# A macaron block of experts and linear attention on one Trainium2 core: the order of its beginning is changed

## Chip, core and metric

The kernel runs on one core of a Trainium2 chip. What counts is the time of one execution on the device in microseconds (us), lower is better. All times below are us unless ns is written.

## The reference

The input x has 2 batch rows of 2048 tokens of 128 values, all in fp32. Three sub-blocks are added to it one after the other:

```python
x = x + 0.5 * ffn(layernorm(x))     # 4 experts, each token takes the one with the largest gate logit
x = x + attn(layernorm(x))          # linear attention over one batch row
x = x + 0.5 * ffn(layernorm(x))     # the same experts again

def ffn(x):
    idx = argmax(softmax(x @ Wg + bg))                       # one of 4
    return gelu(x @ W1[idx] + b1[idx]) @ W2[idx] + b2[idx]   # 128 -> 512 -> 128
def attn(x):
    q, k, v = x @ Wq.T, x @ Wk.T, x @ Wv.T
    qp, kp = elu(q @ proj) + 1, elu(k @ proj) + 1            # 32 features
    return (qp @ (kp.T @ v)) / (qp.sum(-1) + 1e-8)
```

## The kernel before

**Phases, tiles and steps.** There are four phases: feed-forward 0 of row 0, feed-forward 0 of row 1, feed-forward 1 of row 0, feed-forward 1 of row 1. In each phase the 2048 tokens of a row are sorted by expert, so that 16 tiles of 128 tokens (T = 16) hold the tokens of one expert, or of two where experts meet. A phase has V = 19 steps, one for each pair of a tile and an expert that occurs in it; step s of the whole program is phase s // 19, v = s % 19. A step is `up` (L950: 4 fp32 matmuls, each two instructions, weights x tile into `U`), `gelu` (L1124, ACT), `down` (L960: 4 fp32 matmuls into `DN`), and `finish` (L718, DVE), which adds the masked result to the tile in `G`. `residual` (L706, DVE) adds the masked bias of a step ahead of time. `UP_LEAD` = 3: in the program `up(s + 3)` stands behind `down(s)`.

**How a tile gets in.** POOL gathers it by an indirect DMA (`gather`, L416) from a copy of the rows in DRAM, `rows0`, which holds each token's 128 values, its mean and its 1/std. Ahead of each gather but the first stands a pause, a memset of a scratch tile (`rested`, L409). DVE norms the tile into `xn` (`norm`, L697), TensorE transposes it into `TR` (`turn_in`, L941), ACT copies it (`copy_in`, L1119). `GROUPS` (L205) says which tiles are turned together: tiles 0 to 5 singly, the rest in pairs, and `GROUP_AT` at which step; a pair waits for the norms of both.

**Slabs.** The up-weights and the biases of the step's expert are copied inside SBUF by SP's DMA queue into one of 7 buffers (`copy_slab`, L329; 322 KB). The expert comes from a table `v_slab` that the routing makes (`need(rt["visit"])`). The first five slabs are asked for one by one behind the norms of tiles 1 to 3 (L342); behind them on SP stand the two stores of row 1's x into `rows0` (`store_x(1, .)`, L346), then slab 5 and the rest.

**Front.** SP loads row 0's x in four parts, W1, b2, stores row 0's x into `rows0`, loads row 1's x in two parts, then W2. For each row TensorE transposes x by four tiles (`front_turn`, L890), ACT copies that (`front_copy`), TensorE multiplies it with the gate weights (`front_gate`, L898). DVE takes the statistics (`front_stats`, L552; `front_variance`, L557) and POOL 1/std by a pow of 8 columns (`pow_front`, L391), two for a row. The routing is: `route_hot` (L613: logits x 1/std = `lgm`, then the one-hot choice), `counts` (TensorE, L917), `route_slots` (L636: each token's place, ends with `nslot` and `A1`), `route_hots` (L656, DVE: one-hot of the slot, `SL`, three of four groups for row 0, two for the others), `hots` (L1144, ACT: the other groups of `SL`, from `away`), `place_lanes` (L1139, ACT) and `place_tiles` (L458, POOL) for `AV`, `inverse` (TensorE, L923: 16 bf16 matmuls, which need `SL` and `AV`), `route_src` (L682: the indices of the gathers), `route_visits` (L662: the tables of experts).

**Order.** Every engine has its program written out by hand; an engine works in that order and waits at semaphores. TensorE: three idle matmuls (`busy`, L886, on `ident`), the fold of Wg, turns and gates of row 0, `fold`, `counts(0)`, turns and gates of the first half of row 1, `inverse(0)`, the other half, `busy(4)`, then `turn_in` and `up` of the first steps, then the loop. In the loop of phase 0 DVE does the routing of row 1, from `HOT0` = 4: `route_hot` behind `finish(4)`, `route_slots` one step later, `route_hots` two steps later, with ACT's `hots` and `place_lanes` there and in the next step; TensorE's `counts(1)` stands in step 5, `inverse(1)` in steps 7 and 8. Gathers of row 1 start in step `FIRST0` = 8. POOL's gathers 8 to 15 of row 0 stand in steps 0 to 7, each behind the `finish` of the step before, and row 1's two pows in steps 1 and 2.

Of the kernel before, what the change touches and what calls it, by code (L numbers as in the profile page):

```python
# [34 lines left out]
def build(nc, x, wq, wk, wv, proj, w1, b1, w2, b2, wg, bg, out):  # L35
# [3 lines left out]
    P = 128  # L39
# [4 lines left out]
    T = L // P  # L44
# [22 lines left out]
    with ExitStack() as ctx:  # L67
# [108 lines left out]
        s_fold, s_foldd, s_warm, s_av = sem("s_fold"), sem("s_foldd"), sem("s_warm"), sem("s_av")  # L176
# [6 lines left out]
        rt = stages("rt", "lgn lgm a1 hot cnt cb neg sl away sla inv tab visit src")  # L183
# [21 lines left out]
        GROUPS = ((0, 1), (1, 1), (2, 1), (3, 1), (4, 1), (5, 1), (6, 2), (8, 2), (10, 2), (12, 2), (14, 2))  # L205
        GROUP_AT = (-4, -3, -2, -1, 0, 1, 2, 4, 6, 8, 10)


        NORM_LATE = (-5, -4, -3, -2, -1, 0, 1, 1, 2, 3, 4, 5, 6, 7, 8, 9)
        NORM_EARLY = (-5, -4, -3, -2, -1, 0, 0, 1, 1, 2, 2, 3, 4, 5, 7, 9)  # L210

        def groups_of(ph, v):

            return ([(ph, j) for j, at in enumerate(GROUP_AT) if at == v] +
                    [(ph + 1, j) for j, at in enumerate(GROUP_AT) if at + V == v and ph + 1 < 2 * B])

        def group(ph, j):
            return ph * len(GROUPS) + j

        def group_of_tile(k):  # L220
            ph, t = divmod(k, T)
            return group(ph, max(j for j, (first, _) in enumerate(GROUPS) if first <= t))
# [47 lines left out]
        HOT0, HOT1 = 4, 8  # L270
# [14 lines left out]
        def _(eng):  # L285
# [16 lines left out]
            def store_stats(b, h):  # L302
                need(eng, ln0["rstd"], 2 * b + h)
# [38 lines left out]
            for s in range(SLAB_LEAD):  # L342
# [16 lines left out]
        def _(eng):  # L359
            eng.memset(ident[:, :], 0.0).then_inc(s_const, 1)  # L360
            eng.memset(below[:, :], -1.0).then_inc(s_const, 1)
            eng.memset(neghalf[:, :], -0.5).then_inc(s_const, 1)
            eng.memset(mean_w[:, :], 1.0 / P).then_inc(s_const, 1)
# [5 lines left out]
            eng.wait_ge(s_const, 8)  # L369
# [8 lines left out]
            eng.wait_ge(s_const, 11)  # L378
# [30 lines left out]
            def rested():  # L409
# [3 lines left out]
                if k:  # L413
                    eng.memset(rest[:, :], 0.0)  # L414

            def gather(f, b, t, second=False):  # L416
# [3 lines left out]
                else:  # L420
                    rested()
# [49 lines left out]
            EARLY0, NEXT0, NEXT1 = 8, V - FIRST0, 3 * (V - FIRST1) // 2  # L471
# [3 lines left out]
            pow_front(0, 0)  # L475
            pow_front(0, 1)
# [57 lines left out]
        def _(eng):  # L534
# [3 lines left out]
            eng.wait_ge(s_const, 18)  # L538
# [74 lines left out]
            def route_hot(f, b):  # L613
                ph = ph_of(f, b)
                if f == 0:
                    need(eng, fr["mm"], b * NG + NG - 1)
                    need(eng, ln0["rstd"], 2 * b + 1)
# [44 lines left out]
            def route_visits(f, b):  # L662
# [6 lines left out]
                did(eng.tensor_reduce(exf[:, :], ge[:, :, :].rearrange("p e v -> p v e"), AX.X, ALU.add))  # L669
# [568 lines left out]
```

## Time and profile before

| | |
|---|---|
| median of 3 runs | 251.26 us (250.5 to 252.76) |
| profiled execution | 251.77 us, span 249.6 us, mean granted clock 0.977 |
| PE, matmuls | busy 206.6 us (83%), 1696 instructions |
| DVE / ACT / POOL | busy 157.7 / 136.8 / 162.1 us |
| up matmuls, L956 | 85.3 us; down matmuls, L967: 83.8 us |
| chain that ended last | PE 51%, DMA 10%, issue 10%, DVE 9%, POOL 9%, ACT 7% |

The span runs from the first instruction to the last; the profiled execution's own time has 2.17 us more. The chain is followed back from the last instruction: at each step to what released it. The granted clock is TensorE's, 1.0 is its upper level and 0.5 its lower one; the profile knows it only from its first recorded change on, here at 13.1.

### The profile page before, as it was taken

To read this page: it belongs to the slowest core of one execution; us is meant where nothing else is said; L and a number is where in the kernel's file an instruction comes from. 1 tells how busy PE (TensorE), PEld (TensorE's weight loads), DVE (VectorE), ACT (ScalarE), POOL (GpSimd) and SP (SyncE) were. 2 spreads that over 40 slices of the span, in tenths; PEclk is the share of its full clock that TensorE was granted. 3 is DMA by queue.
4 is the path that set the end of the run, shared out by engine and by line. 5 is a ranking of instruction groups with operands and counts; after the bars stand their busy time and mean duration, and the time that the engine had idled before them with its cause. 6 is when DMAs were issued, how large, how long until landed. Compare 5 with 4: busy or idle time off the path is not lost.

```text
span 249.6 us, 6234 instructions
## 1 busy us (share of the span) xinstructions
PE 206.6 (83%) x1696; PEld 190.0 (76%) x1696; DVE 157.7 (63%) x638; ACT 136.8 (55%) x425; POOL 162.1 (65%) x219
## 2 busy tenths in 40 slices
PE   3977696879999898996899899895798396977992
PEld 3867595769999796886889788685787384867992
DVE  2958942696889894797788595686754124333432
ACT  1316174666665997344965878344774225465660
POOL 6414889765577582433078888188858788885675
PEclk9999989997999999999999999999999979999999
DMA  4996589845454542166109544047507634544311
GB/s 109 360 323 152 185 263 351 244 132 177 141 185 159 169 143 67 54 244 234 46 13 321 193 139 144 14 175 263 208 26 250 226 105 150 200 151 161 118 45 42
DMA packets 28454, 41.69 MB, mean 167 GB/s; under 512 B 7795, under 2 KB 14851, under 8 KB 28422
## 3 DMA queue, kind: packets, MB, share of 16 engines
q1 hardware_dynamic: 24448, 34.24, 39.1%
q0 software_dynamic: 3072, 6.82, 10.5%
q8 instruction: 16, 0.26, 0.5%
q10 hardware_dynamic: 902, 0.23, 0.4%
q14 instruction: 16, 0.13, 0.2%
HBM read 9.41 MB, written 6.82 MB: 65 GB/s over the span
## 4 chain that ended last, share of the span: by engine, by line
PE 51%; DMA 10%; issue 10%; DVE 9%; POOL 9%; ACT 7%; another core or an unknown queue 1%; DVEq 1%; SPq 1%; POOLq 0%; ACTq 0%
PE DN L967 20%; PE U L956 19%; DMA X<-in_L_attn_x_dram 6%; DMA G<-rows,src 4%; POOL G L428 4%; ACT hT L1128 3%; PE TR L947 3%; POOL rest L414 2%; PE S L1023 2%; ACT away L1150 2%; PE S L988 2%; DVE ST L794 1%; POOL MR L394 1%; DVE xn L703 1%; DVE G L727 1%
## 5 line engine op out<-in xcount | busy, mean ns | idle before, releaser
L1128 ACT ACTIVATE hT<-U,slab 128x128 f32<-128x128 f32 x304 | 86.4, 369 | 59.9 <-PE U L956 53.7
L956 PE MATMUL U<-hT_in,slab 128*128 (+1 forms) x608 | 85.3, 285 | 2.1 <-issue 1.4
L967 PE MATMUL DN<-W,hT 128*128 (+1 forms) x608 | 83.8, 282 | 0.0
L956 PEld LDWEIGHTS U<-hT_in,slab 128*128 128x128 f32 x608 | 76.5, 197 | 5.0 <-issue 4.1
L967 PEld LDWEIGHTS DN<-W,hT 128*128 128x128 f32 x608 | 75.3, 195 | 1.1 <-issue 0.8
L428 POOL DMA_INDIRECT G<-rows,src x64 | 63.0, 985 | 17.5 <-issue 11.4
L727 DVE SCALAR_TENSOR_TENSOR G<-DN,mask,G 128x128 f32 (+1 forms) x76 | 26.4, 348 | 45.7 <-PE DN L967 23.9
L414 POOL MEMSET rest<- 128x512 f32 x72 | 37.9, 526 | 10.4 <-DVE G L727 3.9
L440 POOL DMA_INDIRECT out_dram<-G x32 | 31.2, 975 | 8.1 <-issue 6.6
L703 DVE TENSOR_SCALAR xn<-G 128x128 f32<-128x128 f32 x64 | 25.6, 424 | 10.9 <-DMA G<-rows,src 7.9
L1122 ACT ACTIVATE hT_in<-TR 128x128 f32<-128x128 f32 (+1 forms) x44 | 14.6, 332 | 29.9 <-PE TR L947 17.8
L947 PE MATMUL TR<-ident,xn 128*128 128x128 f32 x64 | 15.6, 295 | 16.6 <-DVE xn L703 7.4
L715 DVE SCALAR_TENSOR_TENSOR G<-slab,mask,G 128x128 f32 (+1 forms) x60 | 21.6, 360 | 6.8 <-DVE G L727 3.1
L947 PEld LDWEIGHTS TR<-ident,xn 128*128 128x128 f32 x64 | 8.2, 144 | 20.0 <-issue 10.5
L404 POOL TENSOR_TENSOR G<-VE,neghalf 128x4 f32<-128x4 f32 x8 | 8.3, 1034 | 17.5 <-DVE VE L797 17.5
L399 POOL TENSOR_TENSOR RS<-VE,neghalf 128x4 f32<-128x4 f32 x8 | 8.4, 1046 | 13.9 <-DVE VE L739 13.8
L461 POOL TENSOR_TENSOR AV<-A,lane_f 128x256 bf16<-128x256 bf16 x4 | 2.8, 712 | 12.7 <-DVE A L653 8.4
L1117 ACT ACTIVATE xTs<-U 128x512 f32<-128x512 f32 x8 | 4.5, 594 | 10.4 <-PE U L895 10.4
L904 PE MATMUL S<-Wg,xTs 128*128 128x96 f32 x64 | 9.8, 314 | 0.5 <-ACT xTs L1117 0.5
L904 PEld LDWEIGHTS S<-Wg,xTs 128*128 128x128 f32 x64 | 9.5, 230 | 1.0 <-ACT xTs L1117 1.0
L1023 PE MATMUL S<-KV,QT 128*128 128x512 f32 x16 | 8.4, 606 | 2.0 <-DVE KV L784 2.0
L394 POOL TENSOR_TENSOR MR<-VE,neghalf 128x8 f32<-128x8 f32 x4 | 6.7, 1676 | 4.5 <-DVE VE L566 4.4
(159 smaller groups left out, 225.7 us busy)
## 6 DMA issues: line engine op xcount, KB each, us to landing
slab<-W SPq DMA_DIRECT2D x76, 322.0 KB
rows<-G SPq DMA_DIRECT2D x8, 288.0 KB, 2.1
rows<-X SPq DMA_DIRECT2D x4, 512.0 KB, 7.5
X<-in_L_attn_x_dram SPq DMA_DIRECT2D x4, 256.0 KB, 6.0
W<-in_L_ffn_W_dram SPq DMA_DIRECT2D x1, 1024.0 KB, 9.3
X<-in_L_attn_x_dram SPq DMA_DIRECT2D x2, 512.0 KB, 7.2
W<-in_L_ffn_W_dram SPq DMA_DIRECT2D x4, 256.0 KB, 4.7
G<-rows,src POOLq DMA_INDIRECT x64, 2.9
```

Source lines behind the costliest of these rows:

```text
L414: eng.memset(rest[:, :], 0.0)
L428: eng.indirect_dma_start(out=row(f, b, t, 0, RW), out_offset=None, in_=(rows0, rows1)[f][b], in_offset=bass.IndirectOffsetOnAxis(ap=src[f] ...
L440: eng.indirect_dma_start(out=out_rows, out_offset=bass.IndirectOffsetOnAxis(ap=index, axis=0), in_=row(1, b, t), in_offset=None, engine_se ...
L703: ffn["norm"].done(eng.tensor_scalar(xn[k % NXN][:, :], row(f, b, t), row(f, b, t, D, 1), row(f, b, t, D + 1, 1), ALU.subtract, ALU.mult))
L715: ffn["res"].done(eng.scalar_tensor_tensor(out=r, in0=slab[s % NSLAB][:, F + NC:SW], scalar=mask[f][b][:, v:v + 1], in1=r, op0=ALU.mult, o ...
L727: ffn["out"].done(eng.scalar_tensor_tensor(out=r, in0=DN[s % 2][:, 0:D], scalar=mask[f][b][:, v:v + 1], in1=r, op0=ALU.mult, op1=ALU.add))
L904: n = eng.matmul(S1[:, c:c + WG], xTs[k % 2][:, i * P:(i + 1) * P], Wg[:, :], start=True, stop=True)
L947: last = eng.transpose(TR[:, i * P:(i + 1) * P], xn[k % NXN][:, :], ident[:, :])
L956: i = eng.matmul(U[s % 3][:, c * P:(c + 1) * P], slab[s % NSLAB][:, c * P:(c + 1) * P], hT_in[ph % 2][:, bass.ds(v * P - expert_at[s], P)] ...
L967: i = eng.matmul(DN[s % 2][:, 0:D], hT[s % NHT][:, c * P:(c + 1) * P], W2[:, bass.ds(expert_at[s] + c * NE * D, D)], start=(c == 0 and not ...
L1122: ffn["xTs"].done(eng.activation(hT_in[ph % 2][:, first * P:(first + n) * P], TR[:, 0:n * P], ACT.Copy))
L1128: i = eng.activation(hT[s % NHT][:, c * P:(c + 1) * P], U[s % 3][:, c * P:(c + 1) * P], ACT.Gelu, bias=slab[s % NSLAB][:, F + c:F + c + 1])
```

## The change

TensorE's first idle matmuls work on `mean_w`, which POOL now fills first and which has a semaphore of its own; seven of them instead of three, and two more between the first two turns. Slab 0 is copied without the table, since tile 0 always begins with expert 0. `route_visits` is split: the expert of each step (`visit_experts`) is worked out ahead of `route_src`, the tables (`visit_tables`) behind it. Row 1's statistics on DVE give way to the norms of tiles 0 to 3, and the last four statistics and the second variance of row 1 go into steps 0 and 1. In phase 0 all 16 tiles are turned singly, each ahead of the `down` of its step, with a few idle matmuls between the first turns and ups. POOL issues all 16 gathers of row 0 one behind the other, and ahead of gathers 5 to 8 row 1's 1/std, in four pows of 4 columns, stand in for the pause. Row 1's routing moves by one step (`HOT0` = 5), and on ACT `place_lanes` stands ahead of `hots` in every routing.

```diff
         rt = stages("rt", "exf lgn lgm a1 hot cnt cb neg sl away sla inv tab visit src")
...
+        SINGLES, SINGLE_AT = [(t, 1) for t in range(T)], [t - 3 for t in range(T)]
+        PAIRS, PAIR_AT = [(t, 1) for t in range(6)] + [(t, 2) for t in range(6, T, 2)], [-4, -3, -2, -1, 0, 1, 2, 4, 6, 8, 10]
+        GROUPS, GROUP_AT = [SINGLES] + 3 * [PAIRS], [SINGLE_AT] + 3 * [PAIR_AT]
+        NORM_FIRST = (-5, -4, -3, -2, 0, 1, 2, 3, 4, 5, 6, 7, 8, 9, 10, 11)
...
-                return NORM_EARLY if p in (1, 2) else NORM_LATE
-            return ([(ph, t) for t in range(T) if at(ph)[t] == v and (ph, v) != (0, 0)] +
+                return (NORM_FIRST, NORM_EARLY, NORM_EARLY, NORM_LATE)[p]
+            return ([(ph, t) for t in range(T) if at(ph)[t] == v] +
...
-        HOT0, HOT1 = 4, 8
+        HOT0, HOT1 = 5, 8
...
@@ block.sync @@
             def copy_slab(s):
                 ph, v = divmod(s, V)
-                if v % CHUNK == 0:
+                if v % CHUNK == (s == 1):
                     need(eng, rt["visit"], ph)
+                    v -= v % CHUNK
...
             eng.wait_ge(s_foldd, 4)
-            for s in range(SLAB_LEAD):
+            eng.dma_start(slab[0][:, :], W1[:, 0:SW]).then_inc(s_slab[0], 16)
+            for s in range(1, SLAB_LEAD):
                 if s > 1:
                     need(eng, ffn["norm"], s - 1)
                 copy_slab(s)
...
@@ block.gpsimd @@
+            eng.memset(mean_w[:, :], 1.0 / P).then_inc(s_mean, 1)
             eng.memset(ident[:, :], 0.0).then_inc(s_const, 1)
...
-            def pow_front(b, h):
-                lo, hi = h * T // 2, (h + 1) * T // 2
-                need(eng, ln0["ve"], 2 * b + h)
+            def pow_front(b, lo, hi):
+                need(eng, ln0["ve"], 2 * b + lo // (T // 2))
...
-            def rested():
+            def rested(step=None):
                 k = next(count)
                 need(eng, issued, k - 1)
-                if k:
+                if step:
+                    step()
+                elif k:
                     eng.memset(rest[:, :], 0.0)
...
-            for t in range(EARLY0):
-                gather(0, 0, t)
+            for t in range(T):
+                q = (t - 5) * GS
+                gather(0, 0, t, step=functools.partial(pow_front, 1, q, q + GS) if 0 <= q < T else None)
             for v in range(V):
                 s = v
                 begun(s)
-                if v in (1, 2):
-                    pow_front(1, v - 1)
-                if v + EARLY0 < T:
-                    gather(0, 0, v + EARLY0, second=v in (1, 2))
...
@@ block.vector @@
             route_hots(0)
+            visit_experts(0)
             route_src(0, 0)
-            route_visits(0, 0)
-            front_stats(1, 0, H)
+            visit_tables(0, 0)
+            front_stats(1, 0, GS)
+            norm(0, 0)
+            front_stats(1, GS, H)
+            norm(0, 1)
             front_variance(1, 0)
-            norm(0, 0)
+            norm(0, 2)
             front_stats(1, H, H + GS)
-            norm(0, 1)
-            front_stats(1, H + GS, T)
-            norm(0, 2)
-            front_variance(1, 1)
             norm(0, 3)
             load_rows(0, 0)
             for s in range(RES_LEAD):
                 residual(s)
-            norm(0, 4)
             for s in range(2 * B * V):
                 ph, v = divmod(s, V)
                 f, b = divmod(ph, 2)
                 finish(s)
-                if ph == 0 and v == 0:
-                    norm(0, 5)
                 for ahead in norms_of(ph, v):
                     norm(*ahead)
+                if ph == 0 and v == 0:
+                    front_stats(1, H + GS, T)
+                if ph == 0 and v == 1:
+                    front_variance(1, 1)
...
                     if v == hot_at + 5:
-                        route_visits(*r)
+                        visit_experts(ph + 1)
+                        visit_tables(*r)
@@ block.tensor @@
-                    eng.matmul(TR[:, 0:P], ident[:, :], ident[:, :], start=True, stop=True)
+                    eng.matmul(DN[0][:, 0:P], mean_w[:, :], mean_w[:, :], start=True, stop=True)
...
-            eng.wait_ge(s_const, 18)
-            busy(3)
+            eng.wait_ge(s_mean, 1)
+            busy(7)
+            eng.wait_ge(s_const, 17)
...
             front_turn(0)
+            busy(2)
             front_turn(1)
...
             turn_in(0, 0)
+            busy(2)
+            up(0)
             turn_in(0, 1)
-            up(0)
+            busy(2)
+            up(1)
             turn_in(0, 2)
-            up(1)
-            turn_in(0, 3)
+            busy(1)
             up(2)
             eng.wait_ge(s_w["w2"], 16 * NE)
             for s in range(2 * B * V):
                 ph, v = divmod(s, V)
+                if ph == 0 and v + 3 < T:
+                    turn_in(0, v + 3)
                 down(s)
                 for ahead in groups_of(ph, v):
-                    turn_in(*ahead)
+                    if ahead[0] > 0:
+                        turn_in(*ahead)
@@ block.scalar @@
             front_copy(NG + 1)
+            place_lanes(0)
             hots(0, NG - 1)
-            place_lanes(0)
...
                 if ph < B + 1 and v == (HOT0 if ph == 0 else HOT1) + 2:
+                    place_lanes(ph + 1)
                     hots(ph + 1, 2)
-                    place_lanes(ph + 1)
```

## Rows read from the trace of the kernel before

**Rows 1.** Chain of waits in order of time: start, length, what.

```profile
9.45 8.11 DMA X<-in_L_attn_x_dram
...
18.95 2.02 PE S L904 x16
...
23.34 1.20 DMA G<-rows,src
...
70.28 0.89 PE U L956 x8
```

**Rows 2.** Timeline, 3 to 23: start, length, engine, line, form, [idle before <-releaser].

```profile
3.82 1.65 PE L888 MATMUL TR<-ident 128*128 128x128 f32 x6 [3.82 <-POOL q_i L384]
...
10.41 1.86 PE L904 MATMUL S<-Wg,xTs 128*128 128x96 f32 x8
...
11.54 1.65 POOL L394 TENSOR_TENSOR MR<-VE,neghalf 128x8 f32<-128x8 f32 x1 [0.93 <-DVE VE L566]
...
15.03 0.26 DVE L626 TENSOR_TENSOR lgm<-S,MR 128x64 f32<-128x64 f32 x1 [2.51 <-PE S L904]
...
18.30 1.09 ACT L1117 ACTIVATE xTs<-U 128x512 f32<-128x512 f32 x2 [4.55 <-PE U L895]
...
19.19 0.42 DVE L653 TENSOR_TENSOR A<-tile_i,lane_f 128x256 bf16<-128x256 int32 x1
...
19.31 1.28 ACT L1150 ACTIVATE away<-lane_b,nslot 128x128 bf16<-128x128 bf16 x4
...
20.62 0.72 ACT L1153 ACTIVATE SL<-away,one 128x512 bf16<-128x512 bf16 x1
...
21.25 0.49 ACT L1142 ACTIVATE AV<-A,part 128x256 bf16<-128x256 bf16 x1
...
22.43 0.19 DVE L685 COPY tab<-S 128x32 f32<-128x32 f32 x1 [0.59 <-PE S L930]
```

**Rows 3.** Timeline, 31 to 42: tiles 3 to 7 of phase 0.

```profile
31.40 0.60 DVE L703 TENSOR_SCALAR xn<-G 128x128 f32<-128x128 f32 x1 [0.17 <-issue]
...
32.07 0.95 POOL L428 DMA_INDIRECT G<-rows,src  x1 [0.15 <-issue]
...
33.35 1.35 SPq L300 DMA_DIRECT2D rows<-X  x2
...
33.75 0.98 POOL L428 DMA_INDIRECT G<-rows,src  x1 [0.15 <-issue]
...
39.54 0.36 DVE L703 TENSOR_SCALAR xn<-G 128x128 f32<-128x128 f32 x1 [2.11 <-DMA G<-rows,src]
...
41.41 1.15 PE L956 MATMUL U<-hT_in,slab 128*128 x8
```

**Rows 4.** Windows: busy time, granted clock, DMA share, GB/s.

```profile
15.98:17.61 1.63, 0.23 (x2) 0.12 (x3) 1.52 (x9) 0.00 (x0) 0.00 (x0) 1.00 1.03 372
26.51:30.15 3.64, 1.19 (x10) 1.00 (x10) 3.46 (x20) 0.56 (x2) 3.21 (x5) 1.00 0.60 198
30.15:33.57 3.42, 3.42 (x18) 3.28 (x17) 2.31 (x12) 2.00 (x8) 3.00 (x5) 0.50 0.69 236
34.83:38.80 3.97, 3.97 (x37) 3.92 (x36) 1.31 (x4) 2.79 (x12) 3.58 (x5) 1.00 1.01 291
57.46:60.87 3.41, 3.41 (x25) 3.35 (x23) 1.75 (x8) 2.51 (x8) 2.06 (x3) 0.50 0.53 197
```

**Rows 5.** Timeline, 47 to 61: the routing of row 1.

```profile
47.70 0.24 DVE L626 TENSOR_TENSOR lgm<-S,MR 128x64 f32<-128x64 f32 x1
...
56.56 1.28 ACT L1150 ACTIVATE away<-lane_b,nslot 128x128 bf16<-128x128 bf16 x4
...
60.99 1.06 PE L956 MATMUL U<-hT_in,slab 128*128 x8
```

**Rows 6.** Page: a costly group, and a DMA issue with its median to landing.

```profile
L404 POOL TENSOR_TENSOR G<-VE,neghalf 128x4 f32<-128x4 f32 x8 | 8.3, 1034 | 17.5 <-DVE VE L797 17.5
...
G<-rows,src POOLq DMA_INDIRECT x64, 2.9
```

More of the change, by code:

```diff
@@ L3 @@
 from contextlib import ExitStack
+import functools
 import itertools
@@ L182, in build @@
         fr = stages("fr", "xT xTs mm")
-        rt = stages("rt", "lgn lgm a1 hot cnt cb neg sl away sla inv tab visit src")
+        rt = stages("rt", "exf lgn lgm a1 hot cnt cb neg sl away sla inv tab visit src")
         ffn = stages("ffn", "norm xT xTs up hT down res out")
@@ L212, in groups_of @@
         def groups_of(ph, v):
-            return ([(ph, j) for j, at in enumerate(GROUP_AT) if at == v] +
-                    [(ph + 1, j) for j, at in enumerate(GROUP_AT) if at + V == v and ph + 1 < 2 * B])
+            return ([(ph, j) for j, at in enumerate(GROUP_AT[ph]) if at == v] +
+                    [(p, j) for p in range(ph + 1, min(ph + 2, 2 * B)) for j, at in enumerate(GROUP_AT[p]) if at + V == v])
         def group(ph, j):
-            return ph * len(GROUPS) + j
+            return sum(len(GROUPS[p]) for p in range(ph)) + j
         def group_of_tile(k):
             ph, t = divmod(k, T)
-            return group(ph, max(j for j, (first, _) in enumerate(GROUPS) if first <= t))
+            return group(ph, max(j for j, (first, _) in enumerate(GROUPS[ph]) if first <= t))
         def norms_of(ph, v):
             def at(p):
-                return NORM_EARLY if p in (1, 2) else NORM_LATE
-            return ([(ph, t) for t in range(T) if at(ph)[t] == v and (ph, v) != (0, 0)] +
+                return (NORM_FIRST, NORM_EARLY, NORM_EARLY, NORM_LATE)[p]
+            return ([(ph, t) for t in range(T) if at(ph)[t] == v] +
                     [(ph + 1, t) for t in range(T) if ph + 1 < 2 * B and at(ph + 1)[t] + V == v])
@@ L362, in _ @@
             eng.memset(neghalf[:, :], -0.5).then_inc(s_const, 1)
-            eng.memset(mean_w[:, :], 1.0 / P).then_inc(s_const, 1)
             eng.memset(Wg[:, NE:WG], 0.0).then_inc(s_const, 1)
@@ L368, in _ @@
                 eng.memset(MR0[b][:, :, :], 0.0).then_inc(s_const, 1)
-            eng.wait_ge(s_const, 8)
+            eng.wait_ge(s_const, 7)
             for b in range(B):
@@ L407, in _, with gather @@
             count = itertools.count()
-            def rested():
+            def rested(step=None):
                 k = next(count)
                 need(eng, issued, k - 1)
-                if k:
+                if step:
+                    step()
+                elif k:
                     eng.memset(rest[:, :], 0.0)
-            def gather(f, b, t, second=False):
+            def gather(f, b, t, second=False, step=None):
                 if second:
@@ L420, in gather @@
                 else:
-                    rested()
+                    rested(step)
                 if t == 0:
@@ L660, in route_hots, with visit_experts @@
                                                     lane_b[:, :].unsqueeze(1).to_broadcast([P, GS, P]), ALU.is_equal))
-            def route_visits(f, b):
+            def visit_experts(r):
                 e_no = exp_no[:, 1:NE, 0]
@@ L668, in route_visits, with visit_tables @@
                                       vis[:, :].unsqueeze(2).to_broadcast(over_v), ALU.is_ge))
-                did(eng.tensor_reduce(exf[:, :], ge[:, :, :].rearrange("p e v -> p v e"), AX.X, ALU.add))
+                rt["exf"].done(eng.tensor_reduce(exf[:, :], ge[:, :, :].rearrange("p e v -> p v e"), AX.X, ALU.add))
+            def visit_tables(f, b):
+                over_v = [P, NE - 1, VW]
+                need(eng, rt["exf"], ph_of(f, b))
                 did(eng.scalar_tensor_tensor(out=qv[:, :], in0=exf[:, :], scalar=-float(P), in1=q0[:, :], op0=ALU.mult,
@@ L941, in turn_in @@
             def turn_in(ph, j):
-                first, n = GROUPS[j]
+                first, n = GROUPS[ph][j]
                 need(eng, ffn["norm"], tau(ph, first + n - 1))
@@ L1119, in copy_in @@
             def copy_in(ph, j):
-                first, n = GROUPS[j]
+                first, n = GROUPS[ph][j]
                 need(eng, ffn["xT"], group(ph, j))
@@ L1183, in _ @@
             gelu(1)
-            copy_in(0, 3)
             gelu(2)
```

21 lines of the change are left out of this document (10 added, 11 removed).

## The prediction

> **What bounds the kernel now.** I read the chain of waits in order of time first, because the change touches only the first third of the span. It says that nothing TensorE does before 17.6 sets the end: the chain is the transfer of row 1's x (from 9.45, 8.11 long), then row 1's transposes and gate matmuls, then the inverse of row 0's routing, then the first gather [rows 1]. From there the chain is POOL, one gather behind the other. Next I read the timeline of the front by engine, to see which of several inputs of the inverse comes last [rows 2], then the timeline of tiles 3 to 7, where gathers, slabs and the copy of row 1's x share the DMA engines [rows 3], then the windows for the granted clock [rows 4], and last the stretch of row 1's routing [rows 5]. Behind about 61 the steps go at TensorE's pace or wait for things that are counted in steps, so what has been gained or lost by step 12 is carried to the end.
>
> **The clock.** In rows 2 eight gate instructions take 1.86 at 10.41, and sixteen take 2.02 at 18.95 [rows 1]: the first run at the lower of the two levels (1.2 GHz), the second at the upper (2.4), though the clock column shows 1.00 throughout, as it does ahead of the first recorded change. The level fell twice in the part in question, for 30.15 to 33.57 behind a stretch of 3.64 with 1.19 busy, and for 57.46 to 60.87. A stretch of 1.63 with 0.23 busy, at 15.98, did not make it fall [rows 4].
>
> **Part 1, TensorE sooner.** The first matmuls wait 3.82 for the constants [rows 2]; with mean_w alone they start near 1.1. Seven fp32 matmuls are fourteen instructions of 1.65 / 6 = 0.28, 3.9 at most, so they end near 5.0, where the old three ended at 5.47: no cost, and at most 1.1 (3.9 less the 2.7 by which they start sooner) if Wg and the first x came at once. What it can buy: the gates of row 0 at the upper level. lgm waits 2.51 for them and starts at 15.03, while its other input, the pow, ends at 11.54 + 1.65 = 13.19 [rows 2]. So DVE's routing can run 1.8 sooner. Nearly all of that is lost again: in TensorE's order the inverse stands behind the gates of row 1, which can't start before x has landed (17.56) and end near 20.97 [rows 1]; and its last input is ACT's, which also has two row-1 copies ahead (18.30 to 19.39). New order on ACT: placing lanes 0.49, then away 1.28, then SL 0.72, from 19.3 [rows 2]: SL ends near 21.8 and the inverse near 22.1, where tab waited for it until 22.43. **Gain 0.3** at the first gather. visit_experts, three operations moved ahead of route_src, fits in that wait (DVE idles 0.59 before tab); uncovered it would cost 3 x 0.26 = 0.8.
>
> **Part 2, slab 0 without routing, norms sooner, singles.** Slab 0's issue stands behind the W2 loads on SP's queue, so it lands long before tile 0's norm: it takes the first slab off the routing's path, and is worth nothing more, because the tiles come one gather apart, 33.75 - 32.07 = 1.68 [rows 3]. Tile 3's gather (two such steps before 32.07) is issued at 28.7, so now 28.4, lands by the median of 2.9 [rows 6] or a little under near 31.0, and its norm, 0.36 by tile 6's, ends near 31.3, where it ended at 31.40 + 0.60 = 32.0 behind row 1's variance. That **0.7** moves slab 4, and behind it on SP the two stores of row 1's x, from 33.35 to about 32.65. They are 1 MB at 291 GB/s [rows 4], 3.6 and more, so they end near 38.1 instead of 38.8; slab 5 (322 KB, 1.1 at that rate) is queued behind them and lands near 39.4. In before, up(5) started at 41.41 only because tile 6 and 7 were turned as a pair and tile 6's norm waited until 39.54 for its gather, tile 7's longer [rows 3]. Turned singly, up(5) needs tile 5 and slab 5: 39.4. **Gain 2.0 at up(5)**, the first 0.3 included. Singles cost ACT five more copies' overhead, off the path until row 1's routing. The five fillers between turns and ups are ten instructions of about 0.11 to 0.13 each (2.02 / 16), beside copies that TensorE waits for anyway: between 0 and 1.1, taken as 0.
>
> **Part 3, pow in four parts.** POOL's two pows of 1.65 leave the loop of steps, and four of 1.03 [rows 6] stand in for the pause ahead of gathers 5 to 8. Between two gathers lie 1.68 - 0.95 = 0.73 with the pause [rows 3], so each of these gathers is 0.3 to 0.5 later than a plain step; I take 0.5. In exchange no gather waits for a finished step. The added wait: the pow ahead of gather 7 needs row 1's second variance, which DVE does after finish(1) and tile 5's norm. Behind it on POOL are all later gathers and place_tiles(1). By the walk tile 5's norm ends at 36.0, the variance at 36.9 (seven small operations, taken as 0.9, 1.8 at most by lgm's 0.26), the pow at 38.0; gather 7 goes out at 38.1 (35.5 before), lands before 41.5, and its turn is due at 42.2, behind up(6). Taken as 0.
>
> **Part 4, row 1's routing one step later, lanes before hots.** A step is a down and an up of 0.89 each [rows 1] with a turn between, 1.95. From up(5) at 39.4 three of them bring down(5)'s end, two instruction groups behind up(7), to 45.2; finish(5), a norm, a residual with its registers and a statistic lie ahead of lgm, 1.8 by the walk: lgm at about 47.0 instead of 47.70 [rows 5]. But ACT, which does the two hots, the lanes and two gelus in one run, ended that run at 56.56 + 1.28 + 0.72 = 58.6; now the lanes wait for A1 (0.45 more: A starts at 19.19 and ends 0.3 after the old start of away [rows 2], and there are the semaphores), and a single copy (0.3) comes between. So the run again ends at about 58.6, and up(12) follows its copy at 59.0, where it was 60.99 [rows 5]. **Gain at up(12) again 2.0.** The step later for row 1's gathers uses slack: its tiles are normed five steps behind their gathers instead of six.
>
> **The sum.** The profiled execution took 251.77 (span 249.6 and 2.17 around it), 0.5 over the median of 251.26, inside the three runs' 250.5 to 252.76, so I correct nothing: 251.77 - 2.0 = **249.8**, 249.0 to 250.6 with the unknown parts.
>
> **Rivals.**
> A. *The clock falls in a hole that part 1 opens.* With gates and fold done near 14.2, TensorE has only the two count matmuls until x lands at 17.6: a hole of 3.4 against 1.63 in before. The level fell behind 3.64 with 1.19 busy [rows 4]. At the lower level row 1's sixteen gate instructions take 2 x 1.86 = 3.7 instead of 2.02, the turns twice as long, and the inverse ends near 23.5 instead of 22.1: 1.4 for everything behind it, 251.2. Against it: if TensorE isn't raised before 13 at all, the hole doesn't open, and the gain of part 1 isn't there either. The Trainium skill ("TensorE: Matmul & The Clock Gate", What's actually happening) says that the lower level is the default and that activity lifts it, by which busywork at the start is worth nothing across a later hole; that is this rival.
> B. *Tile 5's gather falls behind the stores.* It now goes out at 32.07 - 0.34 + 0.5 = 32.2, against the first store's issue at 32.65; before, it was 1.3 ahead. Tile 6's, issued 0.4 behind the first store, was waited for until 39.54 [rows 3]. If tile 5's is caught like that it lands near 38.5, the variance and gather 7 go 2.8 later than in part 3, down(4) waits for tile 7 until 44.2, and the 2.0 is gone: 251.8. TensorE then idles from 36 to 38.9, and if its level falls, 3.4 at half rate is 1.7 more: 253.5, slower. It decides from a landing past 36.3. The Trainium skill ("DMA: Bandwidth & Descriptors", Queues, rings and completion order) has each DMA engine take turns between queues, packet by packet; by that rule the gather would slip between the stores and B could not be. Tile 6's row speaks against the rule here, not the other way.
> C. *More comes back.* If ACT's run isn't what up(12) waits for and the stretch at 57.46 to 60.87 stays at the upper level, half of 3.41 comes on top: 248.1. For it: the new order keeps TensorE fed through tiles 6 to 8; against it: the holes at counts and at tile 11's norm remain.
> D. *Nothing*: up(5) is held by something I don't see, as the stores going no sooner. Then about 251.3; counted with A.
>
> **How the numbers follow.** Forecast 0.38, A and D 0.25, C 0.25, B 0.12. One per cent, 2.5 us, is about what a measurement of this kernel tells from no change; it lies at 248.75 and 253.8. Faster by more: nearly all of C and a little of the forecast, 0.26. Slower by more: half of B, 0.06. Same: 0.68. The range leaves out a tenth on each side: from 247.5, under C, to 252.9, through A to the first half of B.
>
> **What would show it.** First gather at 23.0 (right) or past 24 (A, with long gate instructions at 19 to 22). lgm at 13.3. The stores' issue at 32.6; up(5) near 39.4 straight behind its slab; norm of tile 5 near 36 (B if 38). lgm of row 1 near 47, SL's end near 58.6, up(12) at 59.0. I'm wrong if up(5) is early and up(12) isn't (ACT or counts longer than I think), or if the later phases give back what step 12 had, at the gathers of row 1 that go one step later.

## The result, and the profile after

The changed kernel takes 261.72 (median of 10 executions, 260.42 to 267.24); the kernel before takes 252.21 beside it. The ratio is 1.039 (95% interval 1.034 to 1.044): 9.5 slower where I forecast 1.5 faster, and outside my range. On another chip, later, it was 1.033 (1.026 to 1.039). Ratios leave out executions over 1.5% above the fastest of their kernel, so a ratio can lie off that of the medians; where that matters both are given.

The profiled execution took 260.73, its span is 258.7, and the mean granted clock is 0.960. Below, late and sooner are against the same start in the trace of the kernel before. First the front, in the timeline of the changed kernel:

```profile
13.16 0.26 DVE L632 TENSOR_TENSOR lgm<-S,MR 128x64 f32<-128x64 f32 x1 [0.81 <-POOL MR L400]
...
17.31 1.97 PE L907 MATMUL U<-ident,X 128*128 128x128 f32 x8 [1.98 <-DMA X<-in_L_attn_x_dram]
19.11 3.73 PE L916 MATMUL S<-Wg,xTs 128*128 128x96 f32 x16
...
24.18 1.19 POOL L436 DMA_INDIRECT G<-rows,src  x1 [5.38 <-DVE src L699]
...
34.06 1.35 SPq L304 DMA_DIRECT2D rows<-X  x2
```

And two windows of it (columns as in [rows 4]):

```profile
13.75:17.31 3.56, 0.23 (x3) 0.12 (x3) 3.21 (x20) 0.00 (x0) 0.00 (x0) 0.81 1.09 363
...
15.98:22.81 6.83, 5.50 (x30) 5.26 (x31) 4.31 (x15) 3.48 (x8) 1.00 (x1) 0.50 1.07 299
```

`lgm` starts 1.9 sooner [rows 2], as forecast (13.3). But TensorE has done with its work at 13.75 and, but for the two count matmuls (0.23), idles until x lands; the granted clock, whose first recorded rise is at 5.74, is at its lower level from 15.98 to 22.81, and the sixteen gates of row 1 take 3.73 instead of 2.02 [rows 1]. The first gather goes out 0.84 later instead of 0.3 sooner. That is rival A, as far as the first gather. It is 0.84 of 9.5.

The chain of waits in order of time (start, length, what) shows the rest. The piece called "issue" is a wait that the profile gives no releaser.

```profile
41.79 1.17 PE U L968 x8
...
43.25 0.88 ACT hT L1147 x3
44.12 0.17 ACT hT_in L1141
44.30 0.23 issue
44.53 1.17 PE U L968 x8
...
56.93 0.88 ACT hT L1147 x3
57.80 0.39 ACT AV L1161
58.20 1.16 ACT away L1169 x4
...
59.38 0.02 ACT SL L1172
59.41 0.60 issue
60.01 0.27 ACT hT_in L1141
60.28 0.23 issue
60.51 2.08 PE U L968 x8
...
65.57 0.27 ACT hT_in L1141
65.83 0.23 issue
66.06 1.15 PE U L968 x8
```

up(5) at 41.79 is 0.4 late [rows 3], no more. But from here the chain goes round and round: up, the gelu of that up on ACT, then ACT's copy of the next tile, then the next up. Up(5) to up(10) start at 41.79, 44.53, 47.26, 50.00, 52.73 and 55.47: 2.74 a step. In the kernel before the same five steps take 2.30 each, so they cost 2.2. The windows of these five steps, first of the changed kernel, then of the kernel before, show that the clock has no part in it (granted 1.00 in both; behind them up(11) meets a fall to the lower level in both, at 60.35 here and at 57.46 before):

```profile
41.79:55.47 13.68, 10.98 (x87) 9.96 (x88) 7.48 (x29) 6.53 (x25) 11.82 (x16) 1.00 0.84 259
```

```profile
41.41:52.90 11.49, 10.41 (x89) 9.79 (x87) 7.53 (x30) 6.41 (x22) 8.24 (x10) 1.00 0.86 261
```

Once it is on the chain, all that ACT does stands in it, the lanes (AV) and hots (away, SL) of row 1's routing too: up(11) is at 60.51, up(12) at 66.06, 5.1 late [rows 5], which is 2.5 more. Another 3.3 is lost up to step 15, which is 8.4 late: from up(14) to up(15) it takes 4.11 against 1.78, because the turn, which is no step ahead any more, waits for a norm that stands behind row 1's tables on DVE. The waits from 52 to 82 (us in all, times, longest) show both:

```profile
PE U L968 <- ACT hT_in L1141: 4.9, 4, 2.3
PE TR L959 <- DVE xn L713: 2.1, 2, 1.8
```

From step 19 to 31 the lag stays at 8.2 to 8.3; the end of the span is 9.1 late. Over the whole span the up matmuls waited 7.3 for the copy, by the page's costly groups; 4.0 of it is ahead of up(11) and up(12):

```profile
L968 PE MATMUL U<-hT_in,slab 128*128 (+1 forms) x608 | 86.0, 286 | 12.5 <-ACT hT_in L1141 7.3
```

### The profile page after: what moved, and what is told of

Read it like the earlier page. It is cut to its first block, busy times and chain, and to the rows that moved or that the text cites. A ratio compares the mean times of both kernels' runs of the same rounds, so it can differ in the third digit from the quotient of the medians.

```text
span 258.7 us, 6287 instructions
## 1 busy us (share of the span) xinstructions
PE 213.0 (82%) x1718; PEld 194.9 (75%) x1718; DVE 157.9 (61%) x638; ACT 136.9 (53%) x430; POOL 162.6 (63%) x219
## 3 DMA queue, kind: packets, MB, share of 16 engines
q0 software_dynamic: 3072, 6.82, 10.2%
## 4 chain that ended last, share of the span: by engine, by line
PE 36%; issue 16%; DVE 11%; POOL 11%; ACT 10%; DMA 10%; another core or an unknown queue 3%; DVEq 1%; SPq 1%; POOLq 0%; ACTq 0%
PE U L968 15%; PE DN L979 13%; DMA X<-in_L_attn_x_dram 6%; ACT hT L1147 5%; POOL G L436 4%; DMA G<-rows,src 3%; POOL rest L422 3%; ACT away L1169 3%; PE TR L959 2%; DVE xn L713 2%; PE S L916 1%; DVE G L737 1%; POOL RS L405 1%; POOL G L410 1%
## 5 line engine op out<-in xcount | busy, mean ns | idle before, releaser
L979 PE MATMUL DN<-W,hT 128*128 (+1 forms) x608 | 85.0, 285 | 0.0
L979 PEld LDWEIGHTS DN<-W,hT 128*128 128x128 f32 x608 | 76.5, 198 | 1.2 <-issue 0.8
L422 POOL MEMSET rest<- 128x512 f32 x70 | 36.8, 526 | 8.3 <-DVE G L737 2.2
L1141 ACT ACTIVATE hT_in<-TR 128x128 f32<-128x128 f32 (+1 forms) x49 | 15.6, 318 | 25.7 <-PE TR L959 18.9
L959 PE MATMUL TR<-ident,xn 128*128 128x128 f32 x64 | 16.6, 298 | 12.6 <-DVE xn L713 6.1
L400 POOL TENSOR_TENSOR MR<-VE,neghalf 128x4 f32<-128x4 f32 (+1 forms) x6 | 7.5, 1249 | 6.6 <-DVE VE L572 6.3
```

What stands on the lines that cost most here:

```text
L959: last = eng.transpose(TR[:, i * P:(i + 1) * P], xn[k % NXN][:, :], ident[:, :])
L979: i = eng.matmul(DN[s % 2][:, 0:D], hT[s % NHT][:, c * P:(c + 1) * P], W2[:, bass.ds(expert_at[s] + c * NE * D, D)], start=(c == 0 and not ...
L1141: ffn["xTs"].done(eng.activation(hT_in[ph % 2][:, first * P:(first + n) * P], TR[:, 0:n * P], ACT.Copy))
```

## Experiments

**Theory 1.** In phase 0 the change turns tile v+3 in the step of its own up, so ACT copies it behind the gelu of the up before: a closed loop of two engines, each waiting for the other in turn. The rivals: the clock's hole; row 1's routing a step later; POOL's gather 7, which now goes behind a pow and so behind a variance of step 1, out at 40.14 instead of 35.47:

```profile
40.14 1.02 POOL L436 DMA_INDIRECT G<-rows,src  x1 [0.19 <-issue]
```

**First four runs.** e1: the changed kernel with each tile turned, copied and normed one step sooner.

```diff
-        SINGLES, SINGLE_AT = [(t, 1) for t in range(T)], [t - 3 for t in range(T)]
+        SINGLES, SINGLE_AT = [(t, 1) for t in range(T)], [t - 4 for t in range(T)]
...
-                if ph == 0 and v + 3 < T:
-                    turn_in(0, v + 3)
+                if ph == 0 and v + 4 < T:
+                    turn_in(0, v + 4)
...
             gelu(1)
+            copy_in(0, 3)
             gelu(2)
```

> The changed kernel with phase 0's tiles still turned one by one, but each turned, copied and normed one step sooner, so that ACT copies tile v+4 ahead of gelu(v+3) and never stands between an up and the next one. Theory 1 (the copy of the tile that the next up needs stands behind the gelu of the step on ACT, so a step of phase 0 is a loop of up 1.17, gelu 1.14, copy 0.2 to 0.3 and semaphores, 2.73, where it was about 1.95): the steps from up(5) to up(10) take 2.0 to 2.2 each, up(10) starts near 52.5 instead of 55.47, up(15) near 70 instead of 76.26, and the kernel takes 252 to 255. Rival (the clock's hole at the start, the row-1 routing one step later, or the gathers of POOL set the pace): no change, 260 to 262. If only a part returns, 256 to 259, both are at work.

e2: the changed kernel with `GROUPS = 4 * [PAIRS]`, the norms of before, and row 1's second statistics and variance ahead of the norms of steps 0 and 1.

> The changed kernel with the turning order of the kernel before: pairs from tile 6 on, the groups turned where they were, norms ahead as they were; row 1's second statistics go ahead of the norms of steps 0 and 1, since gather 7 waits for them. All else of the change stays (TensorE sooner, slab 0 without routing, pow in four parts, row 1's routing one step later, lanes first). Theory 1 (the loop of single turns is the loss): 252 to 255, as with the lead alone, since the steps of phase 0 are again near 1.95. Rival (the other parts are the loss): 259 to 262. What is left above 252.2 is the price of the clock's hole (0.8 at the first gather), of the pow parts on POOL and of row 1's later routing.

e3: the kernel before with `SINGLES`, `t - 3` and `NORM_FIRST` alone, each turn ahead of the down as in the change.

> The kernel before with one part of the change alone: phase 0's tiles turned one by one, each in the step of its own up, with their norms in the order of the change; the start, slab 0, the pows and row 1's routing as before. Theory 1: the steps of phase 0 take 2.7 each and the kernel 258 to 261, the whole loss. Rival: 251 to 253, no change, or 249 to 251 if up(5), no longer waiting for tile 7, brings the 2 us that the prediction saw.

e4: the changed kernel with idle matmuls (fillers) in the hole.

```diff
             fold()
+            busy(6)
             counts(0)
+            busy(8)
```

> The changed kernel with filler matmuls ahead of and behind the two count matmuls of row 0, in the hole of 13.75 to 17.31, so that the granted clock has no reason to fall at 15.98. Theory 1: the sixteen gate matmuls of row 1 take 2.0 instead of 3.73, the first gather goes out at 22.8 to 23.4 instead of 24.18, and the kernel takes 259.5 to 261.7, since the loop of the steps sets the pace from up(5) on whenever it starts and hardly more than that 1 us comes back. Rival (the fall of the clock at the start, or its later falls that come from it, makes the loss): 252 to 256.

Measured: e1 263.21, ratio 1.031 (1.024 to 1.038); e2 262.05, 1.029 (1.021 to 1.037); e3 262.14, 1.028 (1.020 to 1.035); e4 265.36, 1.040 (1.033 to 1.048).

The kernel before took 254.8 beside them. e4 settles rival A, though its time is above the range that I gave. The same window of e4, full now:

```profile
13.75:17.31 3.56, 3.56 (x34) 3.48 (x33) 3.01 (x16) 0.00 (x0) 0.00 (x0) 1.00 1.08 348
```

And its timeline, with row 1's gates and the first gather:

```profile
19.32 2.02 PE L916 MATMUL S<-Wg,xTs 128*128 128x96 f32 x16 [0.25 <-ACT xTs L1138]
...
23.32 1.19 POOL L436 DMA_INDIRECT G<-rows,src  x1 [3.59 <-DVE src L699]
```

The gates are quick again, the first gather goes out where it did in the kernel before, and no time comes back. The hole is real and costs nothing here, because up(5) comes at 41.57 all the same: 0.33 behind the last completion event of its slab, at 41.24.

e3 shows theory 1 in the kernel before, with nothing else changed. Its chain of waits:

```profile
48.59 0.87 ACT hT L1129 x3
49.47 0.17 ACT hT_in L1123
49.64 0.23 issue
49.87 1.17 PE U L955 x8
```

up(6) to up(9) are again 2.73 apart, and step 19 is 7.15 late. The late single turns alone make most of the loss (1.028 of 1.039).

But e1 and e2, which undo them, hardly gain, and there my expectation fell. The timeline of e1, by DVE and POOL, says why:

```profile
40.54 0.34 DVE L713 TENSOR_SCALAR xn<-G 128x128 f32<-128x128 f32 x1 [1.84 <-DMA G<-rows,src]
...
41.85 1.04 POOL L400 TENSOR_TENSOR MR<-VE,neghalf 128x4 f32<-128x4 f32 x1 [5.26 <-DVE VE L572]
...
43.07 1.02 POOL L436 DMA_INDIRECT G<-rows,src  x1 [0.19 <-issue]
```

Row 1's second variance stands behind tile 6's norm on DVE, and that norm waits 1.84 for its gather; POOL waits 5.26 for the variance with all later gathers behind it. up(6) comes at 49.35. So **theory 2**: two chains lie side by side, each dear by itself, and undoing one uncovers the other.

**The second four.** e5 and e6 are e1 and e2 with the statistics and the variance ahead of tile 3's norm; e7 puts POOL's part (pows between the gathers, late variance) into the kernel before, e8 the later routing with the lanes first.

```diff
             norm(0, 2)
-            front_stats(1, H, H + GS)
+            front_stats(1, H, T)
+            front_variance(1, 1)
             norm(0, 3)
...
-                if ph == 0 and v == 0:
-                    front_stats(1, H + GS, T)
-                if ph == 0 and v == 1:
-                    front_variance(1, 1)
```

> The changed kernel with the tiles turned one step sooner, as in the second run, and row 1's second statistics and variance ahead of tile 3's norm, as in the kernel before, so that gather 7's pow finds its variance ready. Theory 2 (two chains overlap, each dear by itself: the loop of single turns on ACT, and gather 7 behind a pow that waits for a variance of step 1; undoing one leaves the other): gather 7 goes out near 37 instead of 43.07, up(6) starts near 43.5 instead of 49.35, and the kernel takes 252 to 255 on a chip where the kernel before takes 252. Rival (row 1's routing one step later, or the singles themselves, make most of it): 258 to 262, with up(6) early all the same.

> The changed kernel with the pairs and leads of the kernel before and row 1's second statistics ahead of tile 3's norm. Theory 2: up(5) near 42 instead of 45.45, no fall of the clock at 44.7, 252 to 255. Rival: 258 to 262. Beside the run with singles one step sooner it tells what pairs cost against singles when nothing else is late; I expect less than 1.5 between the two.

> The kernel before with two edits of the change alone: row 1's pows in four parts between the gathers, and its second statistics and variance in steps 0 and 1 (the variance ahead of that step's norms, which need gather 7). Start, turning and row 1's routing as before. Theory 2: gather 7 goes out near 39 to 40 instead of 35.47, the pair of tiles 6 and 7 is turned 3 to 4 later, up(5) starts near 45 instead of 41.41, and the kernel takes 4 to 7 more than the kernel before. Rival (the pow's wait is harmless without the late turning): no change within 1.5.

> The kernel before with row 1's routing one step later (row 0's and the later phases' order otherwise the same) and the lanes ahead of the last hots on ACT, in all stages. Theory 2: the steps of phase 0 as before to within 1; row 1's first gather 1.5 to 2.5 later, which costs 1 to 2 at the first step of phase 1, as up(18) went from 3.4 to 4.7 late in the run with pairs; 252 to 255 in all where the kernel before takes 252. Rival (slack hides it, as the prediction said): within 0.5 of the kernel before. If it is 4 or more slower, this part is a third dear one.

Measured: e5 254.37 against 252.84, ratio 0.994 (0.988 to 1.001; by the medians 1.006); e6 256.61, 1.010 (1.005 to 1.015; by the medians 1.015); e7 256.07, 1.012 (1.001 to 1.022); e8 254.81, 0.994 (0.987 to 1.001; by the medians 1.008).

With both chains undone the loss is gone: from e1 to e5 the ratio falls by 0.036, from e2 to e6 by 0.019, though on another chip. e7 shows the second chain alone, in the timeline of POOL:

```profile
35.65 1.02 POOL L430 DMA_INDIRECT G<-rows,src  x1 [0.19 <-issue]
...
40.20 1.04 POOL L394 TENSOR_TENSOR MR<-VE,neghalf 128x4 f32<-128x4 f32 x1 [3.54 <-DVE VE L566]
41.43 1.02 POOL L430 DMA_INDIRECT G<-rows,src  x1 [0.19 <-issue]
```

Gather 7 is 6.0 late, up(5) 5.3 (46.73), and step 19 is 4.3 late; 3.2 of it is left in the medians. e8, the routing a step later, is 1.15 late at step 19, 0.96 at step 50 and at nothing by step 60. e6 missed: against e5 the pairs cost 2.2 by the medians, more than the 1.5 that I allowed, since a pair needs tile 7, which comes 2.6 later behind the pows (38.05).

**The third four**, on a chip where the kernel before took 256.52. e9 is the changed kernel with e5's variance alone. e10 changes ACT's order on top of that and leaves TensorE's:

```diff
             gelu(1)
+            copy_in(0, 3)
             gelu(2)
...
-                for ahead in groups_of(ph, v):
+                for ahead in ([(0, v + 4)] if ph == 0 and v + 4 < T else []) + [a for a in groups_of(ph, v) if a[0] > 0]:
                     copy_in(*ahead)
                 if s + UP_LEAD < 2 * B * V:
```

> The changed kernel with one thing undone: row 1's second statistics and variance stand ahead of tile 3's norm again; tiles are turned one by one in the step of their own up, as the change has it. It closes the square of two edits (turning late or one step sooner, variance late or early), of which three corners are known: 1.039, 1.031 and 0.994 of the kernel before. Theory 2 (two chains side by side, the later one decides): gather 7 goes out near 38 instead of 40.14, but a step from up(5) to up(10) still takes 2.73, so 258 to 262, ratio 1.025 to 1.04. Rival (the two losses add): as the lead alone brought 2 and both brought 11, the variance alone should bring some 9, 250 to 253.

> As the run before this one, with one more edit, on ACT alone: the copy of tile v+4 stands ahead of gelu(v+3) instead of behind it, while TensorE's order stays as in the change. Theory 1 (ACT's order makes the loop): the loop of up 1.17, gelu 1.14, copy 0.29, waits 0.15 becomes one of up, turn 0.3, copy 0.3 and the down that TensorE does meanwhile, so a step from up(6) to up(10) takes 2.0 to 2.3 instead of 2.73, and the kernel takes 252 to 256. Rival (what makes the step is TensorE's late turning or DVE's norm, whatever ACT's order): still 2.7 a step and 258 to 262.

Measured: e9 265.08, ratio 1.045 (1.029 to 1.061; by the medians 1.033); e10 261.47, 1.032 (1.022 to 1.041; by the medians 1.019). e9's steps bear theory 2 out: gather 7 goes out at 37.97, and a step takes 2.77 all the same (up(6) 47.32, up(10) 58.39), as it does in the changed kernel across its late gather. Its time says less, since up(5) is at 43.89, 2.1 later than in the changed kernel, behind a last completion event of slab 5 at 43.52. The four corners of late or early turns and variance are then, by the medians, 1.038 (both late), 1.033 (e1), 1.033 (e9) and 1.006 (e5, both undone). e10 answers for theory 1. Its timeline of ACT:

```profile
49.22 0.28 ACT L1138 ACTIVATE hT_in<-TR 128x128 f32<-128x128 f32 x1 [1.07 <-PE TR L956]
49.40 1.14 ACT L1144 ACTIVATE hT<-U,slab 128x128 f32<-128x128 f32 x4
...
51.53 0.28 ACT L1138 ACTIVATE hT_in<-TR 128x128 f32<-128x128 f32 x1 [0.99 <-PE TR L956]
51.70 1.14 ACT L1144 ACTIVATE hT<-U,slab 128x128 f32<-128x128 f32 x4
```

And of PE:

```profile
50.04 1.06 PE L965 MATMUL U<-hT_in,slab 128*128 x8
...
52.35 1.06 PE L965 MATMUL U<-hT_in,slab 128*128 x8
...
54.40 1.06 PE L965 MATMUL U<-hT_in,slab 128*128 x8
```

The copy now stands ahead of the gelu, and ups are 2.11, 2.31 and 2.05 apart from up(6) to up(9): the place of one copy on ACT is the loop. The time fell 3.6 against e9, though not to the 252 to 256 that I had written down: up(5) was already 3.1 late, up(9) to up(10) took 3.75, behind row 1's routing and tile 10's norm on DVE, and up(14) to up(15) 3.92, behind row 1's tables there. So the copy makes the loop, but not all of what late turns cost.

e11 and e12 looked for a version that beats both kernels: e1's lead, e4's fillers, the variance between norms 3 and 4; e12 with `HOT0` = 4 too.

> A version meant to beat both kernels: the changed kernel with tiles turned one step sooner, row 1's second variance between the norms of tiles 3 and 4 (so that it delays neither gather 7 nor tile 3, whose norm was 2.1 late in the run with lead and early variance), and fillers in TensorE's hole at 13.75 to 17.31. Theory 2: first gather near 23.3, up(3) near 35, up(5) near 41.0, and 249 to 251.5 where the kernel before takes 252. Rival (a third wait that I don't see takes up what comes back): 252 to 255.

> The same, with row 1's routing in the step where the kernel before has it instead of one later. If the step later costs what the run with it alone showed at the start of phase 1 (1.15 late at step 19, though nothing at the end), this is 0 to 1.2 less than the version beside it; if ACT's hots then stand in the way of earlier steps, as much more.

Measured: 258.00, ratio 1.012 (1.001 to 1.023; by the medians 1.006), and 256.16, 1.005 (1.001 to 1.010; by the medians 0.999). Missed: tile 4 is turned ahead of down(0), so that TensorE's whole order waited for tile 4's norm at 35.58, and up(3) came at 38.12, 3.0 late.

**The fourth four**, for what was open. e13 and e14 are e11 and e12 with the turn behind the down:

```diff
-                if ph == 0 and v + 4 < T:
-                    turn_in(0, v + 4)
                 down(s)
                 for ahead in groups_of(ph, v):
-                    if ahead[0] > 0:
-                        turn_in(*ahead)
+                    turn_in(*ahead)
```

> The version with lead, later variance between norms 3 and 4 and fillers, with one thing put right on TensorE: tile v+4 is turned behind down(v) instead of ahead of it, so that down(0) no longer waits for tile 4's norm (35.58 in that run, where up(3) then came 3.0 late and the clock fell at 34.2). If that wait is the third one, up(3) starts near 35 instead of 38.12, up(5) near 41.5, and it takes 2 to 3 less than the version before against the kernel before: ratio 0.99 to 1.00. If the pows between the gathers (gather 7 1.7 late, gather 8 2.4) decide, it stays at 1.00 to 1.015.

> The same with row 1's routing in the step where the kernel before has it. By the two runs before this one it is worth 1.2 at the start of phase 1: ratio 0.985 to 1.00. If the first turning is what counts, the same as the version beside it.

> The kernel before with phase 0's tiles 6 to 15 turned singly, each one step ahead of its up and behind that step's down, norms in step: what the prediction wanted of the singles (up(5) needs tile 6 at most, no longer 7), without the loop on ACT. The prediction's reason holds if up(5) starts at 40.2 (tile 6's norm at 39.54 and its turn and nothing else) instead of 41.41 and 1 of it is kept to the end: ratio 0.99 to 1.00. If single turns cost by themselves (five more transposes, copies and semaphores), the steps behind are longer than 1.95 and it takes 1 to 3 more than the kernel before.

> The changed kernel with row 1's routing in the step where the kernel before has it, all else as changed. The single turns alone took 1.028 of the kernel before, the whole change 1.039: if the step later makes the rest, this takes 1.025 to 1.032 and row 1's first gather goes out 2 to 3 sooner than 68.78; if not, 1.035 to 1.042.

Measured: e13 255.90 against 256.48, ratio 0.999 (0.996 to 1.002); **e14 254.75, 0.994 (0.990 to 0.997)**, 1.7 faster by the medians; e15 255.53, 0.997 (0.993 to 1.002); e16 262.67, 1.022 (1.016 to 1.028), a little under what I expected. e14 is faster than both kernels, by less than the one per cent that I had called the least that can be told, and once only. Its steps in the timeline of PE:

```profile
41.93 1.15 PE L967 MATMUL U<-hT_in,slab 128*128 x8 [1.60 <-issue]
...
43.92 1.06 PE L967 MATMUL U<-hT_in,slab 128*128 x8
...
45.82 1.06 PE L967 MATMUL U<-hT_in,slab 128*128 x8
...
47.71 1.06 PE L967 MATMUL U<-hT_in,slab 128*128 x8
```

These are the 1.9 a step of my sum, with single turns. They hold up to up(8); from there row 1's routing stands between, as in the kernel before, and up(10) is at 53.76, 0.9 late. At step 19 e14 is 0.2 sooner, so the trace doesn't tell where its 1.7 comes from. So singles cost nothing that can be told if they are a step ahead and stand behind the down. e15 puts just that into the kernel before and wins nothing either: its up(5) is at 42.67 with a first gather that is 1.43 late, 17.9 behind it where it was 18.1, and slab 5's last completion event is at 42.38.

**The last two**, on one chip: e17 is the kernel before with e3's late turns and e8's later routing, and nothing else; e18 is the changed kernel.

> The kernel before with two edits alone: the tiles of phase 0 turned singly in the step of their own up, and row 1's routing a step later with the lanes ahead of the hots. Alone they took 1.028 and 0.994 of the kernel before; the changed kernel took 1.039, and 1.022 with the routing not a step later. If the two together are the whole change (the step later is harmless only while there is slack, and the loop of single turns takes the slack), this takes 1.035 to 1.042, as the changed kernel beside it. If the rest of the loss lies elsewhere (POOL's pows, the start), it takes 1.022 to 1.030.

> The changed kernel itself on this chip, as the measure for the run beside it: 1.034 to 1.044 of the kernel before, as in the first result, if the ratio holds from chip to chip.

Measured: e17 263.99, ratio 1.034 (1.028 to 1.039); e18 265.04, 1.033 (1.026 to 1.039). Two parts of the change alone are as slow as all of it, both a little under the ranges that I gave. The first gather of row 1, by POOL's timeline of e17:

```profile
68.70 1.04 POOL L430 DMA_INDIRECT G<-rows,src  x1 [8.47 <-DVE src L691]
```

And by that of the changed kernel:

```profile
68.78 1.04 POOL L436 DMA_INDIRECT G<-rows,src  x1 [8.32 <-DVE src L699]
```

In e3 it was at 65.49, in e16 at 65.59; step 15 is at 75.03 and 75.53 there, and at 76.41 and 76.26 in e17 and the changed kernel. How much of the loss the later routing makes at the end stays open: 1.028 (e3) and 1.034 (e17) overlap, and neither these nor 1.022 (e16) and 1.033 (e18) were measured side by side.

## Why the prediction was wrong

**The step that failed** is one sentence of part 2, "Singles cost ACT five more copies' overhead, off the path until row 1's routing", and the one of part 4 that rests on it, a step of "a down and an up of 0.89 each" and a turn, 1.95. I counted the copies and didn't walk through the order on ACT. The copy of the tile that the next up needs now stands behind a gelu that needs the up before it, so up, gelu and copy can't overlap: 1.17 + 1.14 + 0.2 + 0.23 for the wait, 2.74. The loop itself takes 2.2 of the 8.4 that is lost by step 15, and 0.4 was lost by up(5); the rest is row 1's routing, which the same missing lead puts between the steps, on ACT (2.5) and on DVE (most of 3.3). From up(10) to up(12) and from there to up(15) the kernel before takes 8.1 and 6.9, the changed kernel 10.6 and 10.2, and e1, with the lead, 6.4 and 7.3. What shows it: e3 (this edit alone, 1.028), e10 (ACT's order alone, 2.77 to 2.16 a step), e14 (singles with a lead, 1.9 a step).

**Part 1.** lgm 13.16 for 13.3, right. The gain of 0.3 was a loss of 0.84, by rival A's hole, fall of the clock and 3.7 for the gates. I gave A too little and priced it wrong at once: "1.4 for everything behind it" is not so, since e4 brought the gather back and no time. The rule of the Trainium skill that I weighed ("TensorE: Matmul & The Clock Gate", What's actually happening) agrees with this trace: the upper level from 5.74 on, behind the new idle matmuls, where the first recorded change of before is at 13.09, and the lower again from 15.98, across the hole.

**Part 2, up(5) at 39.4.** That up(5) then waits for slab 5 was right. The size was off: the stores went out at 34.06, not 32.65, since tile 3's norm came late with the first gather. Their last completion event in the trace is at 40.26 instead of 38.1, and slab 5's last at 41.18 instead of 39.4, though only five of its sixteen events were recorded; in e14 it is at 41.60, and up(5) starts 0.33 behind it, at 41.93. Two terms were off before that: in the kernel before the stores' last event is at 39.39, where I took 38.8, and 38.1 and 1.1 make 39.2. In the kernel before slab 5's last recorded event is at 40.22 and up(5) at 41.41. So about 0.9 was all that single turns could win there (1.2 less the 0.3 behind the event), not 2.0, and e15 won nothing that can be told.

**Part 3, "taken as 0".** Gather 7 went out at 40.14, not 38.1. In the changed kernel no wait for it shows, but only because the loop is slower: the steps stay 2.74 apart across it. By itself it costs 1.2% (e7), and with the lead and without the early variance most of the change's loss is left (e1). My list of what is queued behind the pow was right, and in the changed kernel the walk held, 2.0 late with finish(1) at 37.35. What I didn't walk is that a norm can wait for its gather ahead of the variance: tile 6's did in e1, for 1.84.

**Part 4.** lgm of row 1 at 50.81 for 47.0, and up(12) at 66.06 for 59.0. Both follow from an up(5) 2.4 behind mine and from the loop: behind up(10) every piece of ACT's run lies on the chain. The 1.95 itself was too short for this stretch, as the kernel before took 2.30 there. Alone, the step later and the lanes first cost nothing that can be told (e8, 0.994, by the medians 1.008).

**Rivals.** A happened and hardly mattered. B did not: tile 5's norm was at 37.61, behind finish(1), not behind its gather. D's sign came true, the stores going no sooner (34.06 against 33.35), so that the 2.0 wasn't there even without the loop. C fell with the loop. None of them was the loop, so the range had no chance to hold it.

## What to carry to other kernels

When two engines hand each other work in turns, write down for each engine which instruction stands directly ahead of the one that the other waits for; an input prepared one step ahead keeps them apart, and without that lead the step becomes the sum of both engines' parts. A lag at one place says little: two late chains can hide each other, so undo suspects in pairs before one is cleared. And an instruction that waits for another engine belongs behind everything in its queue that does not need it.

## What the runs showed that I had not expected

A gather that was issued while the stores ran landed late: tile 6's in e1, issued at 35.58, was still waited for at 40.54, 4.96 later, where the median to landing is 2.9 [rows 6]. In e14 it was 4.42 (34.69 to 39.11). By the rule that I set beside rival B ("DMA: Bandwidth & Descriptors" of the Trainium skill, Queues, rings and completion order) the queues take turns packet by packet, and I had read this as slipping between; these runs show it slowed, as tile 6's row in the kernel before did. Whether it waits for whole stores or takes slow turns with them and with the slabs, no run here shows, so I was too quick to say that the row speaks against the rule.

The kernel before differs from one time and one chip to the next by more than the smaller effects that I was after: its medians beside the runs were 252.2, 254.8, 252.8, 256.5, 256.5 and 255.5, the second and the fifth from the same chip. So times were compared only as ratios to the kernel before beside them, and steps of traces only up to the third phase: the later stretches at the lower clock (near 180 to 220) lie otherwise in nearly every run.
